# Macaron layer (MoE, causal attention, MoE): the mask of the exponents moves from TensorE to GpSimd, with a new static order of the steps

## The chip, the cores and the metric

The kernel runs on one core of a Trainium2 chip. The metric is the device time in microseconds (us) of one launch, and less is better. In the profile PE is TensorE (PEld its weight loads), DVE is VectorE, ACT is ScalarE, POOL is GpSimd and SP is SyncE, the engine that issues nearly all plain transfers here.

## The reference, cut to what matters

The input is 32 sequences of 256 tokens with 128 features, in float32. Three stages follow one another, and each adds to the residual x:

```python
x = x + 0.5 * ffn(layernorm(x))       # wave 1
x = x + attn(layernorm(x))            # wave 0
x = x + 0.5 * ffn(layernorm(x))       # wave 2, the same weights
# attn: 16 heads of width 8
scores = einsum('bhid,bhjd->bhij', Q, K) / sqrt(8)
scores = where(j > i, -inf, scores) - (i - j)      # causal, with a linear decay
out = softmax(scores) @ V ; out @ Wo.T + bo
# ffn: router with 8 experts, the two best with softmax gates, expert = relu(x W1 + b1) W2 + b2
```

## The kernel before, in words

The 8192 tokens are cut into 16 chunks of 512 (two sequences each), and all of x stays on the chip in `xres`. Every stage works chunk by chunk.

**Experts.** Chunks are put into groups (`GROUPS`, L39), three of wave 1 with 3, 4 and 8 chunks and three of wave 2 with 6, 5 and 3. A chunk is normalised (`ln_stats`, `ln_rstd`, `ln_apply`), transposed, routed and gated, and `prefix` works out a row for each token and chosen expert. POOL then scatters the 512 normalised tokens to DRAM with eight indirect DMAs (L796, step `scatter`). When all chunks of a group are there, SP clears the rows behind each expert's last token (`tails`, L688), and the group runs as tiles of 256 rows of one expert each: SP loads rows and weights (`tile_load`, L714 and L719), PE transposes (L1290), multiplies up (L1307) and down (L1315), ACT applies relu (L843), DVE adds the bias (L1136), SP stores. At the end of a group each of its chunks is gathered back with eight indirect DMAs on POOL (L810) and added into `xres` by DVE (`combine`, L1164). Three chunks, `DENSE` (wave 1 chunk 0, wave 2 chunks 14 and 15), skip all of that and run all eight experts over all tokens as 16 tiles each, whose weights SP loads in L695.

**Attention.** POOL adds the output bias to `xres` (`seed`, L820). PE projects q and k (L1261 to L1263), each is split into three bfloat16 pieces, written to DRAM (`bounce_out`, L750 and L753) and read back in a layout with two heads in the two halves of the partitions (`bounce_in`, tiles `q_st` and `k_st`). There are 16 *beats* a chunk, one for each pair of heads and each of the two sequences. A beat of maxima (`score_max`) is four matmuls of scores (L1369), then mask matmuls (L1270), and DVE takes the row maxima (L1210). The maxima are split into pieces and sent as further rows of `q_st` (`send_max`, `post_max`). A beat of exponents (`score_exp`) is four matmuls of transposed scores with the maximum already subtracted (L1394), then four mask matmuls (L1270 through `hide`, L1265), and ACT writes the exponentials to `prob` (L852). After every fourth beat of a chunk PE multiplies by V (`pv`, L1409, 32 small matmuls) and ACT copies the result. `prob` holds two such groups of four, so `score_exp` of the next but one group waits for `pv`. After 16 beats follow `normalise`, `transpose_o` and `project_o`.

**The mask.** Extra rows of `q_st` and `k_st` put -1e30 on the 64 x 64 block above the diagonal of each 128 x 128 block. What is left, the inside of the two diagonal 64 x 64 blocks, is masked by `hide`: matmuls that add -1e30 from a triangular table (`fmax_sb` for the maxima, `fexp_sb` for the exponents).

**What sets the order.** The program is one static list of steps, `SEQ`, and each engine walks it in order and issues its part. The function `schedule` makes the list when the program is built: it books the parts of each step on its engines with the durations in `PARTS` (L64), and of the steps that could begin within `SLACK` of the earliest it takes the one with the lowest turn (`turn_of`), which comes from the chunk number and the offsets in `DUE` (L84). The booked transfers only delay the step behind them: transfers don't queue behind each other in this model. Each engine is strictly in order, so a step that waits holds up all behind it on that engine.

Of the kernel before, what the change touches and what calls it, by code (L numbers as in the profile page):

```python
# [9 lines left out]
ALU = mybir.AluOpType  # L10
# [28 lines left out]
GROUPS = ((1, 1, (3, 4, 8)), (2, 0, (6, 5, 3)))  # L39
# [18 lines left out]
def last_of(g):  # L58
# [6 lines left out]
    "load_x": (("sp", 0.6), ("dma", 4.0)), "load_rest": (("sp", 1.8), ("dma", 3.0)), "load_rows": (("sp", 2.4), ("dma", 3.0)),  # L65
# [4 lines left out]
    "table": (("dve", 2.6),), "tails": (("sp", 6.5), ("dma", 2.2)),  # L70
    "tile_load": (("sp", 1.3), ("dma", 2.2)), "tile_x": (("pe", 0.45), ("act", 0.4)),
# [13 lines left out]
DUE = {"prepare": 80.3, "route_1": 124.5, "next_1": 0.0, "route_2": 19.5, "tiles_1": 30.7, "tiles_2": 0.0, "gather_1": 28.3, "gather_2": 18.2, "maxima": 33.9}  # L85
REACH, SLACK = 0.25, 0.05
# [3 lines left out]
def turn_of(s):  # L90

    kind = s[0]
    if kind in ("load_x", "load_rest", "load_rows"):
        return -100.0
    if kind in ("ln_stats", "ln_rstd", "ln_apply", "transpose_x", "route", "gate", "gate_end", "prefix", "scatter"):
        w, c = s[1], s[2]
        if w == 0:
            return 16 * c - DUE["prepare"]
        if w == 1:
            return -90.0 if c == 0 else 16 * FIRST_OF[GROUP_OF[1, c]] - DUE["route_1"] + DUE["next_1"] * (c - FIRST_OF[GROUP_OF[1, c]])  # L100
        return 16 * c + DUE["route_2"]
# [13 lines left out]
    if kind == "score_exp":  # L115
        return 16 * c + s[2]
# [7 lines left out]
def chains():  # L124
# [21 lines left out]
    for c in range(NC):  # L146
# [5 lines left out]
        rows.append([("score_exp", c, u) for u in range(BEATS)])  # L152
        rows.append([(k, c, g) for g in range(4) for k in ("pv", "take_pv")])
# [4 lines left out]
def schedule():  # L158


    ended, free = {}, {e: 0.0 for e in ("pe", "dve", "act", "pool", "sp")}
    seq, shared, tiles, banks, used, routed, found = [], [0.0], [], [], {}, [], []
# [10 lines left out]
    def after(s):  # L173

        kind, need = s[0], []
        if kind == "ln_stats":
# [4 lines left out]
            if w == 1:  # L181
                need.append((("load_x", c + s[3] - 1), "dma") if c >= 4 else None)
# [69 lines left out]
        elif kind in ("tile_x", "tile_up", "tile_down", "tile_store"):  # L252
            g, t = s[1:]
            if (g, t) not in tiles:
                return None
            m = tiles.index((g, t))
# [92 lines left out]
        elif kind == "pv":  # L349
            c, g = s[1:]  # L350
            need += [(("score_exp", c, 4 * g + 3), "act"), (("project_v", c), "dve")]
            need.append((("take_pv", c, g - 1), "act") if g else (("take_pv", c - 1, 3), "act") if c else None)
        elif kind == "take_pv":
# [22 lines left out]
    def begin(s):  # L376
        need = after(s)
        if need is None:
            return None
        t = free[PARTS[s[0]][0][0]]  # L380
        for other, part in need:
            if other not in ended:
                return None
            t = max(t, ended[other][part] + (REACH if part != PARTS[s[0]][0][0] else 0.0))
        return max(t, shared[0] + REACH) if s[0] in SHARED else t

    while True:
# [30 lines left out]
        if s[0] == "tile_load":  # L418
            tiles.append(s[1:])
        if s[0] in ("tile_x", "tile_up") and (s[0] == "tile_x" or s[1] in DENSE):  # L420
            bank = min(choices(s[1]), key=lambda b: bank_free(b))
            banks.append(bank)
            used[bank] = tiles.index(s[1:])
        seq.append(s)
    assert all(at[r] == len(row) for r, row in enumerate(rows)), [row[at[r]] for r, row in enumerate(rows) if at[r] < len(row)]
    number = {tile: m for m, tile in enumerate(tiles)}
# [33 lines left out]
def macaron_kernel(nc, x, wq, bq, wk, bk, wv, bv, wo, bo, wr, br, wall,  # L460
                   ident, ident_b, half_id, fine_max, fine_exp, before, ones, qrows, krows, enum, base, fulls, upto, turn, zeros,
# [4 lines left out]
    with ExitStack() as ctx:  # L466
# [25 lines left out]
        fexp_sb = sb("fexp_sb", [P, 2, 64], BF16)  # L492
# [146 lines left out]
        exp_done = sem("exp_done")  # L639
        o_zeroed = sem("o_zeroed")  # L640
# [852 lines left out]
```

## Time and profile before

| | us |
|---|---|
| three timed runs | 1300.62, 1301.18, 1292.21 (median 1300.62) |
| the profiled execution, its own time | 1300.55 |
| span in the profile, first to last instruction | 1298.8 |
| outside the span | 1.75 |
| PE, DVE, ACT, POOL busy | 1016.4, 832.3, 550.3, 519.4 |
| mean granted clock of TensorE | 0.88 |

Busy time is the time in which at least one recorded instruction of that engine runs. PE's is the union of pipelined matmuls, so it is no measure of how full the array is. POOL's 464 indirect DMAs each show a further 0.3 us before the next one starts, which isn't in its busy time. The granted clock is the share of 2.4 GHz: 1.00 is 2.4 GHz, 0.50 is 1.2 GHz.

### The profile page before, as it was taken

The numbers are of one execution on the slowest core, as the hardware profiler recorded it, in microseconds if no ns is written. First come the engines' busy times: TensorE is split into PE (matmuls) and PEld (weight loads), VectorE is DVE, ScalarE is ACT, GpSimd is POOL, SyncE is SP. The second block draws the span as 40 slices with busy tenths as digits, with TensorE's granted clock in tenths as the row PEclk, the third lists the DMA queues.
The fourth block names the chain that finished last, engine by engine and source line by source line (L and its number), as shares of the span: only waits on it lengthen the run. The fifth ranks groups of instructions, "written<-read, shape, count | busy, mean of one in ns | idle before, by whom it ended". The sixth has DMA issues, their size and how long they took to land.

```text
span 1298.8 us, 29284 instructions
## 1 busy us (share of the span) xinstructions
PE 1016.4 (78%) x10327; PEld 763.7 (59%) x10327; DVE 832.3 (64%) x3027; ACT 550.3 (42%) x1083; POOL 519.4 (40%) x527
## 2 busy tenths in 40 slices
PE   2678779796977999886679876788678789678887
PEld 1567567663755767664457654455347566356776
DVE  5487567685856887667455656888476345763255
ACT  1224237252542665634434434344345445443433
POOL 2355557536352142128513407632550222750042
PEclk9979899895988999987988887788668889788999
DMA  8656965747488756531797756260516984325874
GB/s 200 152 177 190 259 202 173 216 133 184 140 207 202 202 175 159 135 104 49 203 223 204 223 124 154 70 139 21 129 53 172 274 209 119 96 64 169 228 209 140
DMA packets 159157, 210.38 MB, mean 162 GB/s; under 512 B 22532, under 2 KB 120068, under 8 KB 157956
## 3 DMA queue, kind: packets, MB, share of 16 engines
q1 hardware_dynamic: 144164, 178.08, 52.4%
q0 software_dynamic: 14848, 30.44, 8.1%
q8 instruction: 83, 1.36, 0.4%
q14 instruction: 62, 0.51, 0.1%
HBM read 142.37 MB, written 72.35 MB: 165 GB/s over the span
## 4 chain that ended last, share of the span: by engine, by line
PE 37%; DMA 19%; issue 13%; SPq 10%; DVE 9%; POOL 8%; ACT 3%; POOLq 0%; ACTq 0%; DVEq 0%
PE tile_ps L1315 9%; PE tile_ps L1307 7%; DMA k_st<-zk 6%; POOL yg L810 5%; DMA xs_sb<-xs 5%; PE o_ps L1409 4%; DVE mx_raw L1210 3%; PE score_ps L1369 3%; POOL xs L796 2%; PE score_ps L1270 2%; ACT hid L843 2%; DMA yg<-ys,y_slots 2%; SPq L688 2%; DMA zk<-k_part 2%; DMA wt<-wall_dram 2%
## 5 line engine op out<-in xcount | busy, mean ns | idle before, releaser
L1210 DVE TENSOR_REDUCE mx_raw<-score_ps 128x6 f32<-128x768 f32 x256 | 244.3, 954 | 142.1 <-PE score_ps L1270 140.3
L796 POOL DMA_INDIRECT xs<-xn_r,slots x232 | 227.4, 980 | 245.4 <-DVE slots L1064 181.5
L810 POOL DMA_INDIRECT yg<-ys,y_slots x232 | 223.9, 965 | 202.1 <-DVE y_slots L1126 135.5
L852 ACT ACTIVATE prob<-score_ps 128x768 f32<-128x768 f32 x256 | 207.5, 811 | 197.8 <-PE score_ps L1270 185.0
L843 ACT ACTIVATE hid<-tile_ps,wt 128x256 f32<-128x256 f32 x344 | 144.5, 471 | 232.7 <-PE tile_ps L1307 231.6
L1315 PE MATMUL tile_ps<-wt,hid 128*128 128x128 f32 x1376 | 204.0, 295 | 16.1 <-ACT hid L843 12.8
L1315 PEld LDWEIGHTS tile_ps<-wt,hid 128*128 128x128 f32 x1376 | 178.4, 202 | 36.8 <-ACT hid L843 28.7
L1307 PE MATMUL tile_ps<-xf,wt 128*128 128x256 f32 x596 | 166.7, 406 | 2.9 <-DMA wt<-wall_dram 1.9
L1369 PE MATMUL score_ps<-k_st,q_st 52*128 52x128 bf16 (+1 forms) x1024 | 93.5, 264 | 90.2 <-DMA k_st<-zk 47.7
L1136 DVE TENSOR_TENSOR y_sb<-tile_ps,wt 128x256 f32<-128x256 f32 x172 | 72.5, 422 | 103.6 <-PE tile_ps L1315 99.8
L1409 PE MATMUL o_ps<-prob,v_st 128*9 128x256 f32 (+1 forms) x2048 | 122.1, 390 | 8.4 <-ACT prob L852 8.1
L787 POOL TENSOR_TENSOR rstd<-var_eps,minus_half 128x4 f32<-128x4 f32 x32 | 33.4, 1045 | 217.9 <-DVE var_eps L948 217.7
L1307 PEld LDWEIGHTS tile_ps<-xf,wt 128*128 128x128 f32 x596 | 108.1, 201 | 18.2 <-DMA wt<-wall_dram 2.9
L1369 PEld LDWEIGHTS score_ps<-k_st,q_st 52*128 52x128 bf16 x1024 | 30.4, 96 | 142.6 <-DVE mx_raw L1210 62.9
L1290 PE MATMUL tile_ps<-id_f,xs_sb 128*128 128x128 f32 x298 | 61.4, 299 | 62.8 <-DMA xs_sb<-xs 51.9
L1394 PE MATMUL score_ps<-q_st,k_st 55*128 55x256 bf16 (+1 forms) x1024 | 93.3, 264 | 19.7 <-ACT prob L852 19.4
L833 ACT ACTIVATE xf<-tile_ps 128x256 f32<-128x256 f32 x149 | 55.6, 385 | 117.4 <-PE tile_ps L1290 116.9
L1409 PEld LDWEIGHTS o_ps<-prob,v_st 128*9 128x9 f32 x2048 | 56.8, 102 | 63.2 <-issue 29.7
L1290 PEld LDWEIGHTS tile_ps<-id_f,xs_sb 128*128 128x128 f32 x298 | 38.0, 150 | 78.9 <-DMA xs_sb<-xs 55.9
L1164 DVE SCALAR_TENSOR_TENSOR xres<-yg,gates,xres 128x128 f32<-128x128 f32 x232 | 69.6, 361 | 20.7 <-DMA yg<-ys,y_slots 19.5
L1270 PE MATMUL score_ps<-fexp_sb,half_sb 64*128 64x128 bf16 x1024 | 77.3, 232 | 0.0
L1270 PE MATMUL score_ps<-fmax_sb,half_sb 64*128 64x128 bf16 x1024 | 76.6, 230 | 0.0
(144 smaller groups left out, 1460.1 us busy)
## 6 DMA issues: line engine op xcount, KB each, us to landing
wt<-wall_dram SPq DMA_DIRECT2D x206, 321.0 KB
xs_sb<-xs SPq DMA_DIRECT2D x158, 128.0 KB
ys<-y_sb SPq DMA_DIRECT2D x158, 128.0 KB
q_st<-zq SPq DMA_DIRECT2D x32, 384.0 KB, 7.1
k_st<-zk SPq DMA_DIRECT2D x32, 384.0 KB, 10.8
xs<-zeros_dram SPq DMA_DIRECT2D x54, 128.0 KB, 2.6
zq<-q_part SPq DMA_DIRECT2D x16, 384.0 KB
zk<-k_part SPq DMA_DIRECT2D x16, 384.0 KB
```

What stands on the lines that cost most here:

```text
L796: nc.gpsimd.indirect_dma_start(out=xs[g], out_offset=bass.IndirectOffsetOnAxis(ap=slots[:, n % R_BUFS, a * TT + tt:a * TT + tt + 1], axis= ...
L810: nc.gpsimd.indirect_dma_start(out=yg[:, n % 2, a, tt, :], out_offset=None, in_=ys[g], in_offset=bass.IndirectOffsetOnAxis(ap=y_slots[:, n ...
L843: nc.scalar.activation(hid[:, m % T_BUFS, j, :], tile_bank[BANK[m]][:, j, :], ACT.Relu, bias=wt[:, m % W_BUFS, W_B1 + j:W_B1 + j + 1]).the ...
L852: nc.scalar.activation(prob[:, h:h + 2, b, :, :].rearrange("p h s n -> p h (s n)"), score_ps[:, 2:4, 0:3 * P], ACT.Exp).then_inc(exp_done, 1)
L1210: nc.vector.tensor_reduce(out=mx_raw[:, b, pair, :, :], in_=score_ps[:, 0:2, 0:3 * P].rearrange("p a (s n) -> p a s n", n=P), op=ALU.max, ...
L1270: last = mm(blocks[:, 0:3:2, 64 * k:64 * k + 64], half_sb[rows, k, :], fine[rows, :, :], start=False, stop=k == 1)
L1290: last = tr(tile_bank[BANK[m]][:, 0, k * P:(k + 1) * P], xs_sb[:, n % X_BUFS, k, :], id_f[:, :])
L1307: last = mm(tile_bank[BANK[m]][:, j, :], wt[:, m % W_BUFS, W_1 + j * P:W_1 + (j + 1) * P], x_in, start=True, stop=True)
L1315: last = mm(tile_bank[BANK[m]][:, 0, k * D:(k + 1) * D], hid[:, m % T_BUFS, j, k * P:(k + 1) * P], wt[:, m % W_BUFS, W_2 + j * D:W_2 + (j ...
L1369: mm(score_ps[:, a, cols], q[rows, pair, i0:i0 + P], k[rows, pair, b * T:i0 + P], start=i == 0, stop=False)
L1394: mm(score_ps[:, 2 + a, cols], k[rows, pair, j0:j0 + P], q[rows, pair, j0:(b + 1) * T], start=j == 0, stop=False)
L1409: last = mm(o_ps[32 * hh:32 * hh + HD + 1, b * T + j * P:(b + 1) * T], v_st[c % 3][:, 2 * b + j, h, :], p, start=j == 0, stop=j == 1)
```

## The change

1. **Mask of the exponents.** `score_exp` no longer calls `hide`, so PE runs four matmuls in a beat where it ran eight; the table `fexp_sb` and its load are gone. A new step `cut` on POOL follows each beat: two `affine_select` instructions, one for each head of the pair, each over the two diagonal 128 x 128 blocks in `prob` (128 partitions x 256 float32 elements, in place), which put zero above the diagonal. `pv` waits for `cut` instead of ACT's exponential. The mask of the maxima stays on PE.
2. **Groups of wave 2**: 7, 5 and 2 chunks instead of 6, 5 and 3. The number of tiles stays 206.
3. **Durations and offsets of the scheduler**: longer transfers, a beat of exponents booked at 0.34 us of PE instead of 0.62, `cut` booked at 1.1 us of POOL, other values of `DUE`, and the loads of x spread out instead of all first.

```diff
-GROUPS = ((1, 1, (3, 4, 8)), (2, 0, (6, 5, 3)))
+GROUPS = ((1, 1, (3, 4, 8)), (2, 0, (7, 5, 2)))
...
-    "load_x": (("sp", 0.6), ("dma", 4.0)), "load_rest": (("sp", 1.8), ("dma", 3.0)), "load_rows": (("sp", 2.4), ("dma", 3.0)),
+    "load_x": (("sp", 0.6), ("dma", 5.0)), "load_rest": (("sp", 1.8), ("dma", 4.0)), "load_rows": (("sp", 2.4), ("dma", 7.0)),
...
-    "project_v": (("pe", 1.0), ("dve", 1.15)), "bounce_out": (("sp", 3.6), ("dma", 3.0)), "bounce_in": (("sp", 2.2), ("dma", 4.0)),
+    "project_v": (("pe", 1.0), ("dve", 1.15)), "bounce_out": (("sp", 3.6), ("dma", 5.0)), "bounce_in": (("sp", 2.2), ("dma", 10.0)),
...
-    "post_max": (("sp", 3.3), ("dma", 2.2)), "score_exp": (("pe", 0.62), ("act", 0.82)), "pv": (("pe", 1.55),),
-    "take_pv": (("act", 0.6),), "normalise": (("pe", 0.65), ("dve", 0.55)), "transpose_o": (("pe", 0.65), ("act", 0.65)),
+    "post_max": (("sp", 3.3), ("dma", 2.2)), "score_exp": (("pe", 0.34), ("act", 0.82)), "pv": (("pe", 1.55),),
+    "cut": (("pool", 1.1),), "take_pv": (("act", 0.6),), "normalise": (("pe", 0.65), ("dve", 0.55)), "transpose_o": (("pe", 0.65), ("act", 0.65)),
...
-DUE = {"prepare": 80.3, "route_1": 124.5, "next_1": 0.0, "route_2": 19.5, "tiles_1": 30.7, "tiles_2": 0.0, "gather_1": 28.3, "gather_2": 18.2, "maxima": 33.9}
+DUE = {"prepare": 77.9, "route_1": 174.9, "next_1": 6.3, "route_2": 24.9, "tiles_1": 74.3, "tiles_2": 0.0, "gather_1": 36.2, "gather_2": 176.9, "maxima": 15.6}
...
-    if kind in ("load_x", "load_rest", "load_rows"):
-        return -100.0
+    if kind == "load_x":
+        return 16.0 * s[1] - 160.0
+    if kind in ("load_rest", "load_rows"):
+        return -80.0
...
+        rows.append([("cut", c, u) for u in range(BEATS)])
...
+                if s[0] == "cut":
+                    c, u = s[1:]
+                    first, b = 2 * (u // 2) % 8, u % 2
+                    pool.wait_ge(exp_done, BEATS * c + u + 1)
+                    for h in (first, first + 1):
+                        diagonal = prob[:, h, b, 0:3:2, :]
+                        last = nc.gpsimd.affine_select(diagonal, diagonal, [[0, 2], [1, P]], ALU.is_ge, 0.0, base=0,
+                                                       channel_multiplier=-1)
+                    last.then_inc(cut, 1)
...
-                            mm(score_ps[:, 2 + a, cols], k[rows, pair, j0:j0 + P], q[rows, pair, j0:(b + 1) * T],
-                               start=j == 0, stop=False)
-                    for a in range(2):
-                        last = hide(score_ps[:, 2 + a, 0:3 * P], a, fexp_sb)
+                            last = mm(score_ps[:, 2 + a, cols], k[rows, pair, j0:j0 + P],
+                                      q[rows, pair, j0:(b + 1) * T], start=j == 0, stop=j == 1)
...
-                    pe.wait_ge(exp_done, BEATS * c + 4 * g + 4)
+                    pe.wait_ge(cut, BEATS * c + 4 * g + 4)
```

What the new numbers do to the order, at the three places that the prediction speaks of. Lines of the changed kernel are 17 to 26 higher than those of the kernel before for the same instruction.

**The start, SP's queue.** `wt` are expert weights of the dense chunk 0, `xres` are chunks of x, `q_st` and `k_st` get their constant rows. Before, the twelve loads of x (chunks 4 to 15) and eleven tables stand ahead of these rows:

```order
L670 DMA fexp_sb<-fine_exp_dram 128x128
L677 DMA q_st<-qrows_dram 16x4096 x2
L677 DMA k_st<-krows_dram 16x4096 x2
L677 DMA q_st<-qrows_dram 16x4096 x2
L677 DMA k_st<-krows_dram 16x4096 x2
L677 DMA q_st<-qrows_dram 16x4096 x2
L677 DMA k_st<-krows_dram 16x4096 x2
L695 DMA wt<-wall_dram 128x642 x16
```

Now, straight behind the first tables:

```order
L678 DMA xs<-zeros_dram 16x2048 x6
L689 DMA xres<-x_dram 128x4x128
L712 DMA wt<-wall_dram 128x642 x4
L689 DMA xres<-x_dram 128x4x128
L687 DMA o_t<-wq_dram 128x128
```

The first four weight loads moved ahead of eleven of the twelve loads of x and of all constant rows.

**A group of beats and its product with V, PE's queue** (chunk 11, heads 12 to 15). `q_st,k_st` are the scores of the exponents, `k_st,q_st` those of the maxima, `o_t` belongs to `normalise`, `xt_r` to `route`. Before:

```order
L1394 MATMUL score_ps<-q_st,k_st 128x256 x2
L1394 MATMUL score_ps<-q_st,k_st 128x128 x2
L1270 MATMUL score_ps<-fexp_sb,half_sb 128x2x64 x4
L1417 MATMUL shared_ps<-id_f,o_t 128x128 x4
L1369 MATMUL score_ps<-k_st,q_st 128x128 x2
L1369 MATMUL score_ps<-k_st,q_st 128x256 x2
L1270 MATMUL score_ps<-fmax_sb,half_sb 128x2x64 x4
L1409 MATMUL o_ps<-prob,v_st 9x256 x4
```

Now:

```order
L1420 MATMUL score_ps<-q_st,k_st 128x256 x2
L1420 MATMUL score_ps<-q_st,k_st 128x128 x2
L1395 MATMUL score_ps<-k_st,q_st 128x128 x2
L1395 MATMUL score_ps<-k_st,q_st 128x256 x2
L1296 MATMUL score_ps<-fmax_sb,half_sb 128x2x64 x4
L1356 MATMUL shared_ps<-wr_sb,xt_r 128x8 x4
L1420 MATMUL score_ps<-q_st,k_st 128x256 x2
L1420 MATMUL score_ps<-q_st,k_st 128x128 x2
L1395 MATMUL score_ps<-k_st,q_st 128x128 x2
L1395 MATMUL score_ps<-k_st,q_st 128x256 x2
L1296 MATMUL score_ps<-fmax_sb,half_sb 128x2x64 x4
L1433 MATMUL o_ps<-prob,v_st 9x256 x4
```

The four `fexp_sb` matmuls are gone, and more steps stand between the last beat of a group and its `pv`: over the 64 groups the median number of PE steps there was 2 and is now 6.

**The last scatters, POOL's queue.** `xs<-xn_r` are scatters (8 a chunk), `yg<-ys` gathers, `rstd` layer norms, `xres<-xres,bo_bc` the seed. Before, from the scatter of wave 2 chunk 11 to the last one, chunk 13:

```order
L796 DMA xs<-xn_r,slots 14592x128 x8
L787 TENSOR_TENSOR rstd<-var_eps,minus_half 128x4
L796 DMA xs<-xn_r,slots 14592x128 x8
L810 DMA yg<-ys,y_slots 128x128 x40
L787 TENSOR_TENSOR rstd<-var_eps,minus_half 128x4 x2
L796 DMA xs<-xn_r,slots 14592x128 x8
```

Now, from chunk 12 to chunk 13:

```order
L813 DMA xs<-xn_r,slots 10496x128 x8
L838 AFFINE_SELECT prob<-prob 128x2x128 x4
L827 DMA yg<-ys,y_slots 128x128 x2
L838 AFFINE_SELECT prob<-prob 128x2x128 x2
L827 DMA yg<-ys,y_slots 128x128 x6
L838 AFFINE_SELECT prob<-prob 128x2x128 x2
L827 DMA yg<-ys,y_slots 128x128 x10
L838 AFFINE_SELECT prob<-prob 128x2x128 x4
L804 TENSOR_TENSOR rstd<-var_eps,minus_half 128x4
L838 AFFINE_SELECT prob<-prob 128x2x128 x12
L813 DMA xs<-xn_r,slots 10496x128 x8
```

Forty gathers stood ahead of the last scatter, now there are 18 with 24 selects, mixed.

One more thing of the order is not seen in a single queue, the room that the list gives to a reload of q and k. This is the number of PE steps between `bounce_in` of a chunk and the first `score_max` that reads it, chunks 0 to 15:

```
before   8  9  5  7 43 45 44 10  7 73 52 39 22  6 10 65
now     13  9 39 42 61 83 41 42 40  6 33 77 46 62 39 63
```

## Rows read from the trace of the kernel before

**Rows 1.** The page: busy time by engine.
```profile
PE 1016.4 (78%) x10327; PEld 763.7 (59%) x10327; DVE 832.3 (64%) x3027; ACT 550.3 (42%) x1083; POOL 519.4 (40%) x527
```

**Rows 2.** The page: the chain that ended last, by engine.
```profile
PE 37%; DMA 19%; issue 13%; SPq 10%; DVE 9%; POOL 8%; ACT 3%; POOLq 0%; ACTq 0%; DVEq 0%
```

**Rows 3.** Busy time by stretch: length, engines, granted clock, DMA share, GB/s.
```profile
42.00:185.00 143.00, 115.71 (x797) 98.02 (x797) 98.60 (x476) 48.40 (x123) 79.83 (x77) 0.89 0.69 194
185.00:1170.00 985.00, 786.59 (x8835) 570.61 (x8830) 660.46 (x2235) 451.83 (x837) 406.54 (x412) 0.86 0.59 153
1170.00:1298.80 128.80, 104.87 (x673) 88.73 (x671) 53.46 (x188) 46.73 (x118) 24.27 (x25) 0.96 0.64 185
...
802.00:975.00 173.00, 126.17 (x1717) 79.88 (x1718) 126.56 (x410) 73.87 (x109) 85.59 (x87) 0.79 0.38 89
...
1092.00:1170.00 78.00, 59.63 (x752) 38.62 (x749) 56.58 (x221) 36.37 (x56) 47.97 (x50) 0.82 0.30 86
```

**Rows 4.** Waits of PE: us in total, times, longest.
```profile
PE tile_ps L1290 <- DMA xs_sb<-xs: 51.9, 14, 7.3
PE score_ps L1369 <- DMA k_st<-zk: 47.7, 7, 9.5
...
PE o_ps L1409 <- ACT prob L852: 8.1, 10, 1.1
```

**Rows 5.** ACT's exponentials from 801.7 us: ns min/median/max, first and last start us.
```profile
L852 ACT ACTIVATE prob<-score_ps x65: 783/811/813, 801.7 to 975.4; 128x768 f32<-128x768 f32 x65
```

**Rows 6.** Groups of instructions: the mask matmuls of the exponents.
```profile
L1270 PE MATMUL score_ps<-fexp_sb,half_sb 64*128 64x128 bf16 x1024 | 77.3, 232 | 0.0
```

**Rows 7.** Timeline, a beat of exponents on PE, at 1.2 GHz and at 2.4 GHz.
```profile
887.00 0.53 PE L1394 MATMUL score_ps<-q_st,k_st 55*128 55x256 bf16 x4
887.32 0.42 PE L1270 MATMUL score_ps<-fexp_sb,half_sb 64*128 64x128 bf16 x4
...
891.55 0.33 PE L1394 MATMUL score_ps<-q_st,k_st 55*128 55x256 bf16 x4
891.72 0.27 PE L1270 MATMUL score_ps<-fexp_sb,half_sb 64*128 64x128 bf16 x4
```

**Rows 8.** Timeline, PE at the start and SP's first weight loads.
```profile
29.54 1.12 PE L1323 MATMUL shared_ps<-id_f,xn_r 128*128 128x128 f32 x4 [0.28 <-DVE logit L992]
41.91 3.78 PE L1307 MATMUL tile_ps<-q_f,wt 128*128 128x256 f32 x8 [11.25 <-DMA wt<-wall_dram]
```

**Rows 9.** Timeline of POOL near the end.
```profile
1097.05 0.98 POOL L810 DMA_INDIRECT yg<-ys,y_slots  x1 [24.10 <-DVE y_slots L1126]
...
1147.04 1.06 POOL L787 TENSOR_TENSOR rstd<-var_eps,minus_half 128x4 f32<-128x4 f32 x1
...
1157.10 1.05 POOL L796 DMA_INDIRECT xs<-xn_r,slots  x1 [3.14 <-DVE slots L1064]
```

**Rows 10.** Groups of POOL: busy us and mean ns of one, idle before.
```profile
L796 POOL DMA_INDIRECT xs<-xn_r,slots x232 | 227.4, 980 | 245.4 <-DVE slots L1064 181.5 <-issue 61.8 <-DMA ys<-y_sb 1.2
...
L820 POOL TENSOR_TENSOR xres<-xres,bo_bc 128x512 f32<-128x512 f32 x16 | 20.5, 1279 | 65.4 <-DVE xn L966 63.5 <-DMA ys<-y_sb 1.8
...
L768 POOL MEMSET hid<- 128x2048 f32 x1 | 1.8, 1805 | 0.3 <-POOLq L1480 0.3
```

**Rows 11.** One line on DVE: duration ns min/median/max.
```profile
L1164 DVE SCALAR_TENSOR_TENSOR xres<-yg,gates,xres x232: 334/345/2131, 199.1 to 1281.9; 128x128 f32<-128x128 f32 x116
```

**Rows 12.** Timeline of DVE beside the seed on POOL, two places.
```profile
459.73 1.80 DVE L984 CAST xa_hi<-xt 128x512 fp32r<-128x512 f32 x1
459.96 1.27 POOL L820 TENSOR_TENSOR xres<-xres,bo_bc 128x512 f32<-128x512 f32 x1
...
608.86 2.73 DVE L1164 SCALAR_TENSOR_TENSOR xres<-yg,gates,xres 128x128 f32<-128x128 f32 x3
609.55 1.28 POOL L820 TENSOR_TENSOR xres<-xres,bo_bc 128x512 f32<-128x512 f32 x1
```

**Rows 13.** Groups of DVE: the cast of x.
```profile
L984 DVE CAST xa_hi<-xt 128x512 fp32r<-128x512 f32 x16 | 8.2, 515 | 0.0
```

More of the change, by code:

```diff
@@ L114, in turn_of @@
         return 16 * c - DUE["maxima"] + 8 * s[2]
-    if kind == "score_exp":
+    if kind in ("score_exp", "cut"):
         return 16 * c + s[2]
@@ L181, in after @@
             if w == 1:
-                need.append((("load_x", c + s[3] - 1), "dma") if c >= 4 else None)
+                need += [(("load_x", k), "dma") for k in range(max(c, 4), c + s[3])]
             if w == 2:
@@ L253, in after @@
             g, t = s[1:]
-            if (g, t) not in tiles:
+            if (g, t) not in number:
                 return None
-            m = tiles.index((g, t))
+            m = number[g, t]
             if kind in ("tile_x", "tile_up"):
@@ L350, in after @@
             c, g = s[1:]
-            need += [(("score_exp", c, 4 * g + 3), "act"), (("project_v", c), "dve")]
+            need += [(("cut", c, 4 * g + 3), "pool"), (("project_v", c), "dve")]
             need.append((("take_pv", c, g - 1), "act") if g else (("take_pv", c - 1, 3), "act") if c else None)
+        elif kind == "cut":
+            c, u = s[1:]
+            need.append((("score_exp", c, u), "act"))
+            need.append((("cut", c, u - 1), "pool") if u else (("cut", c - 1, BEATS - 1), "pool") if c else None)
         elif kind == "take_pv":
@@ L376, in begin @@
     def begin(s):
[L377 to L382, printed above, removed]
-                return None
-            t = max(t, ended[other][part] + (REACH if part != PARTS[s[0]][0][0] else 0.0))
+        engine = PARTS[s[0]][0][0]
+        if s not in known:
+            if s in missing and missing[s] not in ended:
+                return None
+            need = after(s)
+            if need is None:
+                return None
+            t = 0.0
+            for other, part in need:
+                if other not in ended:
+                    missing[s] = other
+                    return None
+                t = max(t, ended[other][part] + (REACH if part != engine else 0.0))
+            if s[0] in ("ln_apply", "tile_load", "tile_x", "tile_up", "find"):
+                return max(t, free[engine])
+            known[s] = t
+        t = max(known[s], free[engine])
         return max(t, shared[0] + REACH) if s[0] in SHARED else t
@@ L418, in schedule @@
         if s[0] == "tile_load":
+            number[s[1:]] = len(tiles)
             tiles.append(s[1:])
@@ L422, in schedule @@
             banks.append(bank)
-            used[bank] = tiles.index(s[1:])
+            used[bank] = number[s[1:]]
         seq.append(s)
     assert all(at[r] == len(row) for r, row in enumerate(rows)), [row[at[r]] for r, row in enumerate(rows) if at[r] < len(row)]
-    number = {tile: m for m, tile in enumerate(tiles)}
     return [(s[0], number[s[1:]]) if s[0].startswith("tile_") else s for s in seq], tiles, banks
@@ L639, in macaron_kernel @@
         exp_done = sem("exp_done")
+        cut = sem("cut")
         o_zeroed = sem("o_zeroed")
@@ L642, in macaron_kernel @@
         o_copied = sem("o_copied")
[L644 removed]
+        ROUTER_LOADS, REST_LOADS = 10, 11
         block = ctx.enter_context(nc.Block())
```

17 lines of the change are left out of this document (8 added, 9 removed).

## The prediction

> **What bounds the kernel now.** I read the page's busy times first [rows 1]. PE is the fullest engine (1016 of 1299 us), DVE has 832 and POOL 519, to which come the 0.3 us behind each of the 464 indirect DMAs (61.8 us of "issue" at 204 of the scatters [rows 10]): 519 + 139 = 658. The chain of waits [rows 2] names PE in 37%, transfers in 19%, DVE in 9% and POOL in 8%, with 13% "issue". So no engine bounds the whole. The windows [rows 3] cut the run at the first exponential (185 us) and the last (1170 us). PE is idle for 27 us of the first stretch shown, 198 of the second, 24 of the third, and for nearly all of the first 42 us. Stretches without tiles are the worst: from 802 to 975 us, 64 beats [rows 5], so 43 us a chunk, PE and DVE are both busy for only 73% of the time. PE's waits [rows 4] give two transfers as the largest items, 51.9 us for rows of tiles and 47.7 us for reloads of k, while it hardly waits for the exponentials before `pv` (8.1 us).
>
> **The sum, made against the profiled execution's own time, 1300.6 us** (span 1298.8 and 1.8 around it, which is also the median of the three timed runs to 0.1 us).
>
> *a. Mask matmuls of the exponents gone: -45 us.* There are 256 beats with four each. The group's busy time is 77.3 us [rows 6], but that isn't what they cost, because they overlap the four matmuls ahead of them. In [rows 7] at 2.4 GHz the beat ends at 891.72 + 0.27 = 891.99, and without them at 891.55 + 0.33 = 891.88, 0.11 us earlier. At 1.2 GHz it is 887.32 + 0.42 = 887.74 against 887.53, 0.21 us. So the bounds are 0.11 x 256 = 28 us and the whole 77 us. I take 0.175 us a beat, near the ends of the beats, since those are what ACT waits for: 45 us.
>
> *b. The start: -20 us.* PE has finished routing at 30 us and then waits to 41.9 us for the first expert weights [rows 8], which stand behind twelve loads of x and the constant rows in SP's queue. Now they stand behind one. The statistics of chunks 4 to 7 also leave the front of DVE's list, and routing begins earlier with it. The gain is between 0 (if scatters or x limit the stage) and 25 us. PE was busy for 116 of the 143 us that follow [rows 3], so most of a shift of this front survives: 20.
>
> *c. Reloads of k and q with room: -38 us.* Before, eight chunks had at most ten PE steps between reload and use, and PE waited in seven places, 47.7 us [rows 4]. Now two chunks have fewer than ten (chunks 1 and 9) and the rest 13 or more. Between 0 and 60 us (the upper end takes some of the 51.9 us for rows of tiles with it, which come through the same queue). Six of the eight go: 47.7 x 6/8 = 36, with a little of the other, 38.
>
> *d. Gathers ahead of the last scatter: -15 us.* From 1097.05 to 1147.04 us POOL issues forty gathers, and the layer norm and the scatter of the last routed chunk stand behind them (1157.1) [rows 9], and with them the last group's tiles. PE is idle for 18.4 of the 78 us there [rows 3]. The new list has 18 gathers there and a full group of tiles beside them. Between 0 and 18; I take 15. The last group is two chunks rather than three, so after the last exponential only 29 dense tiles are left instead of 47 tiles; that moves PE's work and doesn't remove it, so I give it nothing by itself.
>
> *e. The selects as a new step ahead of `pv`: +20 us.* The trace has no select. From below: POOL's memset writes 2048 elements in 1.81 us, 0.88 ns each, so 256 elements take at least 0.23 us. From above: the seed with two inputs takes 1.279 us for 512 [rows 10], 2.5 ns each, so 0.64 us for 256. The pair of a beat is between 0.46 and 1.28 us; I take 1.1 us, near the seed's row, because it is an instruction that reads and writes as that one does. That is 282 us more on POOL, to 658 + 282 = 940. A group's `pv` now waits for ACT, then for POOL to reach its fourth pair. What stands ahead on POOL can be indirect DMAs (0.98 and 0.3 us each), layer norms that wait for DVE, or scatters that wait for slots (181.5 us of such waits before [rows 10]). The median of six PE steps instead of two between beat and `pv` is room for some 3 us, which covers a pair and one indirect DMA. Below: 0, if the room always does. Above: 64 groups x 1.28 = 82 us. I take 20, one late group in four.
>
> *f. DVE held by POOL: +40 us.* This is the cost that the scheduler doesn't book. The addition into `xres` has a median of 0.345 us and once takes 2.131 [rows 11]; at 608.86 us three of them take 2.73 us while the seed runs on POOL, and at 459.73 us a cast takes 1.80 instead of 0.515 [rows 12, 13]. In both places DVE goes on when the seed ends. Seven of the sixteen seeds hold DVE in this way, 9 us in all (1.8 and 1.3 of it in these rows), on 20.5 us of seeds. At the same rate 282 us of selects would hold DVE for 282 x 9/20.5 = 125 us, to 957 in all. That is the upper bound on the end of the kernel; the lower is 0. Many selects run while DVE takes maxima out of PSUM, and DVE has waits to absorb a hold. I take a third, 40 us.
>
> On this there is a rule in the Trainium skill, "SBUF — State Buffer", section "Who interferes with whom": a DVE instruction with two SBUF inputs, or one that uses both ports for a copy or cast, and a GpSimd instruction that reads SBUF take a port pair from one another for a whole instruction, while reductions never do. By this rule the trace agrees in the casts and additions of rows 11 and 12. It speaks against the change, and would also put holds on POOL, which no row here shows.
>
> The skill also prices the select otherwise: "GPSIMD Engine Reference", section "3.1 Elementwise — side-by-side cycle accounting", has 512 elements in 769 ns for the best one-input loops. An estimate from that page is 0.77 us a pair, 197 us in all, and the sum would be some 15 us lower; no trace here shows it.
>
> Sum: 1300.6 - 45 - 20 - 38 - 15 + 20 + 40 = 1242.6 us, so 1243.
>
> **The rivals.**
>
> *A. POOL decides, and the kernel becomes slower: 1357 us.* In a stretch without tiles a chunk needs on POOL 16 pairs of selects, eight scatters and eight gathers at 1.28 us (20.5) and 3.4 us of layer norms and seed: 23.9 + 32s, with s the time of one select. At s = 0.55 that is 41.5 us, just under the 43 us that such a chunk takes now. At s = 1.0, with both instructions waiting for DVE or for each other, it is 56. The list has some 8.8 chunks' beats without tiles (72 beats and 69), so 8.8 x 13 = 114 us onto 1243: 1357. It is slower than before from 8.8 x (23.9 + 32s - 43) = 58, s = 0.80 us. For it: the near tie at 0.55, and the holds of rows 12. Against: the seed's row, per element, gives 0.64 at most.
>
> *B. The new order fills the holes as it was laid out and the holds stay off the path: 1175 us.* Then e. and f. are 20 together, c. is 60, b. 22 and d. 18: 1300.6 - 45 - 22 - 60 - 18 + 20 = 1175.6. For it: 99.6 us of PE's idle time is for two kinds of transfers [rows 4], and PE is idle 283 us in all. Against: the list still models no queue of transfers, and DVE and PE hold each other in stretches without tiles.
>
> *C. The gains and the new waits cancel: 1293 us.* Masks off give 28, the start 15, and c. and d. return elsewhere because DVE and POOL are now as full as PE (957, 940 and 1016 - 45 = 971 us), +35: 1300.6 - 28 - 15 + 35 = 1293. For it: three engines that wait for one another in order, where there was one fullest. Against: it needs both e. and f. near their upper halves.
>
> **How the numbers follow.** Forecast 56%, A 13%, B 19%, C 12%. The forecast's own range is 1205 to 1282, from e. and f. at half and at double and c. at half. The range takes B's time nearly in and goes half the way to A's, with its milder forms: 1178 to 1318. About 1% (13 us) is what a measurement of this kernel can tell from no change. Faster by over 1% is under 1287.6: all of B and nine tenths of the forecast and a little of C, 0.73. Within 1%: most of C and an edge of the forecast, 0.12. Slower: A and the rest of C, 0.15.
>
> **What would show each step right or wrong.** a.: a beat of exponents on PE is about 0.33 us long at 2.4 GHz, and PE's busy time falls by 25 to 77 us, to 940 to 990. b.: the first expert matmul begins before 25 us, and the first exponential before 175. c.: PE's waits for k fall from 47.7 to about 12. d.: no block of more than 20 gathers ahead of the last scatter in time, and under 90 us from the last exponential to the end. e.: the select's mean duration is near 0.55 us, and PE waits for POOL before `pv` for about 20 us. f.: additions, casts and layer norms on DVE have longer means, and DVE's busy time rises above 832 by 50 to 125 us. The prediction is wrong if the select takes 0.8 us or more, if PE's total wait for transfers stays near 100 us, or if DVE's busy time doesn't move.

## The result and the profile after

The changed kernel takes 1243.14 us (median of four runs, 1241.05 to 1245.52) against 1300.9 us for the kernel before: a ratio of 0.957, 95% interval 0.952 to 0.962. The prediction was 1243. The ratios here and below leave out the few executions in which the same kernel ran in a slower state with a lower granted clock; the medians in us take in all. As the experiments show, the total is right and the sum under it is not: its parts are wrong by 22 to 56 us and cancel, which is luck.

The profiled execution took 1245.52 us, span 1243.8, mean granted clock 0.879 (before 0.880). The page of the changed kernel: busy time by engine, and the chain that ended last.

```profile
PE 987.6 (79%) x9303; PEld 723.1 (58%) x9303; DVE 856.3 (69%) x3027; ACT 548.1 (44%) x1083; POOL 717.3 (58%) x1039
...
PE 28%; DVE 16%; POOL 14%; SPq 13%; issue 13%; DMA 12%; ACT 3%; POOLq 0%; ACTq 0%; DVEq 0%
```

Against [rows 1], PE has 1024 matmuls less but only 28.8 us less to do, DVE 24 us more, POOL 198 us more. In the chain [rows 2] PE went from 37% to 28%, DVE from 9 to 16 and POOL from 8 to 14. The windows of the changed kernel, cut at the first and the last exponential:

```profile
42.00:206.00 164.00, 130.07 (x856) 110.67 (x856) 113.07 (x604) 53.85 (x140) 98.36 (x95) 0.84 0.69 199
206.00:1166.30 960.30, 774.73 (x7919) 542.82 (x7918) 671.22 (x2109) 460.11 (x866) 576.53 (x892) 0.88 0.62 162
1166.30:1243.80 77.50, 64.38 (x436) 55.16 (x436) 50.88 (x183) 27.00 (x63) 28.58 (x33) 0.97 0.57 170
```

The last stretch has shrunk from 128.8 [rows 3] to 77.5 us, the first has grown. The waits of PE in the changed kernel (us in total, times, longest), to be held against [rows 4]:

```profile
PE score_ps L1395 <- DVE mx_raw L1236: 36.3, 52, 4.7
PE tile_ps L1316 <- DVE y_sb L1162: 36.0, 18, 10.1
PE tile_ps L1316 <- DMA xs_sb<-xs: 30.3, 9, 9.0
...
PE o_ps L1433 <- POOL prob L838: 11.2, 12, 2.3
...
PE score_ps L1395 <- DMA k_st<-zk: 2.8, 1, 2.8
```

The wait for k has all but gone (47.7 to 2.8), and that for rows of tiles fell from 51.9 to 30.3. The second row has grown, PE behind DVE's addition of a tile's result. Before it was

```profile
PE tile_ps L1290 <- DVE y_sb L1136: 10.7, 3, 8.0
```

DVE's own waits tell one thing that this addition was late for: the store of an earlier tile's result out of the same buffer, a transfer that SP issues (before, this took 2.3 us, once).

```profile
DVE y_sb L1162 <- DMA ys<-y_sb: 47.6, 14, 10.1
```

The select among the groups of POOL in the changed kernel (busy us and mean ns of one, idle before):

```profile
L838 POOL TENSOR_SCALAR_AFFINE_SELECT prob<-prob 128x256 f32<-128x256 f32 x512 | 199.6, 420 | 188.4 <-ACT prob L878 180.5 <-DMA ys<-y_sb 6.9
```

and its durations there (ns min/median/max, first and last start us):

```profile
L838 POOL TENSOR_SCALAR_AFFINE_SELECT prob<-prob x512: 396/406/926, 245.5 to 1168.8; 128x256 f32<-128x256 f32 x171
```

A select takes 0.42 us, not the 0.55 that I assumed, and POOL waits 180.5 us for ACT: it has room. All 512 together are some 7 us over their median, so POOL is hardly held in them. The timeline of the changed kernel at the start, PE on its two expert blocks:

```profile
17.06 2.05 PE L1333 MATMUL tile_ps<-q_f,wt 128*128 128x256 f32 x4
...
42.86 2.08 PE L1333 MATMUL tile_ps<-q_f,wt 128*128 128x256 f32 x4 [10.84 <-DMA wt<-wall_dram]
```

The first expert matmul comes 25 us earlier than in [rows 8], and then the same wait stands 1 us later than before: SP issues the constants, the constant rows and eight loads of x between the two blocks of weights. And the place where DVE is held longest in the changed kernel, a timeline of DVE and POOL:

```profile
627.53 5.92 DVE L1190 SCALAR_TENSOR_TENSOR xres<-yg,gates,xres 128x128 f32<-128x128 f32 x4
...
627.94 5.10 POOL L838 TENSOR_SCALAR_AFFINE_SELECT prob<-prob 128x256 f32<-128x256 f32 x14
```

Of these four additions one takes 4.99 us, where the median is 0.346. Fourteen selects in a row, started every 0.36 us, let DVE in only when the last of them had begun. So a hold can last much longer than one select. It rarely does: of the 232 additions 26 took over 1.25 times the median, and 24 of these stayed under 0.71 us. The longest hold of a normalisation (`xn`) is this one, with six selects in a row:

```profile
561.59 2.26 POOL L838 TENSOR_SCALAR_AFFINE_SELECT prob<-prob 128x256 f32<-128x256 f32 x6
561.68 2.25 DVE L992 TENSOR_SCALAR xn<-xres,mv,rstd 128x128 f32<-128x128 f32 x4
```

The first of the four takes 1.11 us where the median is 0.34, and ends 1.06 us ahead of the row.

### The profile page after: what moved, and what is told of

It is laid out like the page before. It is cut to its first block, busy times and chain, and to the rows that moved or that the text cites. A ratio compares the mean times of both kernels' runs of the same rounds, so it can differ in the third digit from the quotient of the medians.

```text
span 1243.8 us, 27747 instructions
## 1 busy us (share of the span) xinstructions
PE 987.6 (79%) x9303; PEld 723.1 (58%) x9303; DVE 856.3 (69%) x3027; ACT 548.1 (44%) x1083; POOL 717.3 (58%) x1039
## 4 chain that ended last, share of the span: by engine, by line
PE 28%; DVE 16%; POOL 14%; SPq 13%; issue 13%; DMA 12%; ACT 3%; POOLq 0%; ACTq 0%; DVEq 0%
POOL xs L813 6%; PE o_ps L1433 5%; PE tile_ps L1341 5%; POOL yg L827 5%; PE tile_ps L1333 5%; DVE mx_raw L1236 4%; DMA ys<-y_sb 4%; DMA xs_sb<-xs 4%; POOL prob L838 3%; SPq L759 3%; DMA xs<-xn_r,slots 2%; PE score_ps L1395 2%; SPq L705 2%; ACT hid L869 1%; DVE xres L1190 1%
## 5 line engine op out<-in xcount | busy, mean ns | idle before, releaser
L838 POOL TENSOR_SCALAR_AFFINE_SELECT prob<-prob 128x256 f32<-128x256 f32 x512 | 199.6, 420 | 188.4 <-ACT prob L878 180.5
L1341 PE MATMUL tile_ps<-wt,hid 128*128 128x128 f32 x1376 | 200.9, 292 | 13.2 <-ACT hid L869 11.4
L1433 PE MATMUL o_ps<-prob,v_st 128*9 128x256 f32 (+1 forms) x2048 | 123.1, 393 | 12.3 <-POOL prob L838 11.2
L1395 PE MATMUL score_ps<-k_st,q_st 52*128 52x128 bf16 (+1 forms) x1024 | 95.3, 269 | 40.7 <-DVE mx_raw L1236 36.3
L1190 DVE SCALAR_TENSOR_TENSOR xres<-yg,gates,xres 128x128 f32<-128x128 f32 x232 | 75.5, 386 | 24.4 <-DMA yg<-ys,y_slots 23.3
L1296 PE MATMUL score_ps<-fmax_sb,half_sb 64*128 64x128 bf16 x1024 | 78.7, 236 | 0.0
```

What stands on the lines that cost most here:

```text
L838: last = nc.gpsimd.affine_select(diagonal, diagonal, [[0, 2], [1, P]], ALU.is_ge, 0.0, base=0, channel_multiplier=-1)
L1341: last = mm(tile_bank[BANK[m]][:, 0, k * D:(k + 1) * D], hid[:, m % T_BUFS, j, k * P:(k + 1) * P], wt[:, m % W_BUFS, W_2 + j * D:W_2 + (j ...
L1395: mm(score_ps[:, a, cols], q[rows, pair, i0:i0 + P], k[rows, pair, b * T:i0 + P], start=i == 0, stop=False)
L1433: last = mm(o_ps[32 * hh:32 * hh + HD + 1, b * T + j * P:(b + 1) * T], v_st[c % 3][:, 2 * b + j, h, :], p, start=j == 0, stop=j == 1)
```

## The experiments

Ratios are to the kernel before on the same chip, with 95% intervals. To compare across chips I turn them into us by 1300.9; the differences between two kernels then have an uncertainty of some 8 to 13 us.

**Which half of the change pays.** The first kernel has the new order and the old mask, without the `cut` step's code:

```diff
-                    for h in (first, first + 1):
-                        diagonal = prob[:, h, b, 0:3:2, :]
-                        last = nc.gpsimd.affine_select(...)
...
+                    for a in range(2):
+                        last = hide(score_ps[:, 2 + a, 0:3 * P], a, fexp_sb)
...
-                    pe.wait_ge(cut, BEATS * c + 4 * g + 4)
+                    pe.wait_ge(exp_done, BEATS * c + 4 * g + 4)
```

> The changed kernel's order of work, groups and constants of the scheduler, but the mask of the exponents stays on PE as before (four small matmuls a beat, one constant more to load) and POOL has no selects. It separates the order from the mask. My theory now: moving the mask has saved PE only the 29 us by which its busy time fell, and has cost about as much in waits and holds of DVE, so this kernel is near the changed one: 1243 + 29 (up to 45) - 25 = 1247 to 1263 us, I take 1255. By the terms on record (masks -45, selects as a step +20, DVE held +40) it would be faster than the changed kernel by 15 us: 1228. Rival 1, the whole gain is the order's: 1243 within 5. Rival 2, the room that the missing mask matmuls gave PE is what paid: 1290 or more.

Measured: 1198.87 us (1187.04 to 1205.21), ratio 0.9195 (0.912 to 0.927). All four numbers on record missed it: the order alone is worth 105 us (98 by the medians, which the later expectations go by), some 10 either way, and the moved mask takes 49 of them back. This kernel beats both the one before and the changed one. Its busy time by engine, from the page:

```profile
PE 981.4 (82%) x10327; PEld 747.5 (62%) x10327; DVE 823.4 (69%) x3027; ACT 550.9 (46%) x1083; POOL 520.3 (43%) x527
```

and its waits of PE (us in total, times, longest):

```profile
PE tile_ps L1307 <- DVE y_sb L1153: 32.1, 16, 8.4
PE tile_ps L1307 <- DMA xs_sb<-xs: 30.1, 7, 7.6
PE score_ps L1386 <- DVE mx_raw L1227: 24.6, 41, 2.2
```

With all the mask matmuls in it PE is busy for 6 us *less* than in the changed kernel. The mean granted clock is 0.912 against 0.879.

The opposite kernel has the old order, and a `cut` behind every beat, with the changed kernel's code for it on POOL:

```diff
+SEQ = [x for s in SEQ for x in ((s, ("cut",) + s[1:]) if s[0] == "score_exp" else (s,))]
...
-                    for a in range(2):
-                        last = hide(score_ps[:, 2 + a, 0:3 * P], a, fexp_sb)
...
-                    pe.wait_ge(exp_done, BEATS * c + 4 * g + 4)
+                    pe.wait_ge(cut, BEATS * c + 4 * g + 4)
```

> The kernel before, with its own order, groups and scheduler, but the selects on POOL in place of the mask matmuls, each pair put on POOL's list straight behind the place of its beat. It separates the mask from the order. My theory: there the room between a beat and pv is about two PE steps, and POOL's list has blocks of up to forty gathers into which selects must be squeezed, so pv waits for POOL more than in the changed kernel; 1285 to 1330 us, I take 1300 (no gain: -29 of PE's work, +25 of holds and waits, and whatever the short room adds). Rival, the mask alone brings most of the gain: 1255 or less.

Measured: 1392.39 us, ratio 1.0725 (1.064 to 1.082): slower by 94 us, outside my range. The first row of PE's waits says where:

```profile
PE o_ps L1418 <- POOL prob L823: 101.0, 38, 7.7
```

**The mask split in two.** Next the changed kernel without the selects (`pv` waits for `exp_done`), and the old order without mask matmuls and without selects. Both leave out the inner mask of the exponents.

> The changed kernel with the selects left out and pv waiting for the exponentials instead: exponents above the diagonal inside the 64-wide diagonal pieces are not masked at all, so that part of the computation is missing. It gives the price of terms e and f together (selects as a step, DVE held). My theory now, from DVE's busy time (+24 us) and PE's waits for POOL (11 us): about 25 us faster than the changed kernel, 1218. By the terms on record: 60 us faster, 1183. Rival, selects lie beside other work for nothing: 1240 within 4.

> The kernel before, its own order, without the mask matmuls of the exponents and without selects: the mask inside the 64-wide diagonal pieces is left out. With the mask-only kernel (1392.4 us) it splits the +96 us into what leaving PE gives and what the selects cost. By term a on record: 1297 - 45 = 1252, so that the selects cost 140 in the old order. If, as in the new order, taking the mask off PE is worth nothing: 1297 within 10, selects 95.

Measured: 1205.51 us, ratio 0.9279 (0.923 to 0.933), between my two numbers, and 1298.34 us, ratio 0.9976 (0.995 to 1.000), which is the second case. So the selects cost 38 us in the new order and 97 in the old; and taking the mask off PE gains 3 us in the old order (0 to 7) and loses 11 in the new (the intervals overlap, so no loss is shown). PE's freed time shows on the page of the old order without the mask:

```profile
PE 1001.0 (77%) x9303; PEld 729.0 (56%) x9303; DVE 832.2 (64%) x3027; ACT 548.2 (42%) x1083; POOL 519.2 (40%) x527
```

A group of 77.3 us [rows 6] has left and PE is busy for 15.4 us less, and idle for 17 more. ACT's wait for the beats is the quantity on which term a rested. In the kernel before (us in total, times, longest):

```profile
ACT prob L852 <- PE score_ps L1270: 185.0, 133, 11.2
```

and in its order without the masks:

```profile
ACT prob L852 <- PE score_ps L1394: 193.6, 138, 12.5
```

The beats are shorter, and ACT waits no less for them. In the new order it is the same: 115.5 us with the masks on PE, 112.8 without masks and selects. A stretch of 200 us in two kernels with one order, first the order-only kernel:

```profile
780.00:980.00 200.00, 165.76 (x2265) 113.75 (x2265) 164.74 (x542) 103.47 (x168) 94.75 (x95) 0.91 0.55 136
```

and without masks and selects:

```profile
780.00:980.00 200.00, 163.86 (x1929) 105.90 (x1933) 162.40 (x540) 102.51 (x167) 89.79 (x92) 0.85 0.56 135
```

DVE and ACT do nearly the same work in these 200 us, POOL 5 us less. PE is almost equally busy with 336 matmuls fewer (300 of them the masks), and the granted clock went from 0.91 to 0.85: more of its time is at 1.2 GHz, less at 2.4. These 200 us show it strongest; from 206 to 1100 us PE's busy time goes from 751.8 to 737.4 and the clock from 0.92 to 0.89. From the other side, with each mask given twice:

```diff
+                        hide(score_ps[:, 2 + a, 0:3 * P], a, fexp_sb, end=False)
                         last = hide(score_ps[:, 2 + a, 0:3 * P], a, fexp_sb)
```

> The order-only kernel (mask of the exponents on PE, new order; 1198.9 us) with the four mask matmuls of a beat of exponents given twice, which changes no value of the result that survives. It measures what such matmuls cost in this order, from the other side: with them 1198.9, without them and without selects 1205.5. Theory 1, term a as on record (0.175 us a beat): +45, 1244. Theory 2, PE's work there lies in time that PE would wait anyway, and more columns keep its granted clock up (0.912 with the masks, 0.890 without): 1199 within 10, and a clock of 0.91 to 0.94.

Measured: 1214.6 us, ratio 0.9328 (0.927 to 0.938), clock 0.915: +17 us for a second set, some 12 either way, 0.07 us a beat. That is between the theories, nearer to the second. No cost is shown of the first set, some is of the second. And the masks of the maxima, taken off the changed kernel:

> The changed kernel, but the fine mask matmuls of the maxima go too (four small ones a beat): the row maximum is then taken over the later keys of its own 64-wide piece as well, which shifts the exponents and leaves the softmax the same, since the select zeroes those exponentials. Nothing moves to another engine. If PE's work between DVE's maxima is on the path as the exponents' masks were, PE's busy time falls by 29 us and the time by 15 to 35: 1218. Rival, DVE and the transfers set the stretches in which the maxima are taken, and the masks there are hidden: 1238 to 1245.

Measured: 1241.73 us, ratio 0.9564 (0.952 to 0.961): the rival, nothing. The group that left had 78.7 us; in the profiled executions PE's busy time fell by 8 (to 979.5) and the mean clock from 0.879 to 0.855. That profile is the slowest of five runs (1255.44 us); the other four have clocks of 0.864 to 0.872, those of the changed kernel 0.879 to 0.883. No masks were worth taking off PE here.

**What the selects cost.** Half as many more, placed on pieces where they change nothing:

```diff
+                    middle = prob[:, first:first + 2, b, 1, :]
+                    nc.gpsimd.affine_select(middle, middle, [[0, 2], [1, P]], ALU.is_ge, 0.0, base=P, ...)
```

> The changed kernel with a third select a beat, 256 elements in place over two pieces that lie wholly below the diagonal, so that it changes nothing: 256 more of 0.42 us, 107 us more on POOL, all ahead of pv. If POOL is near the limit (busy 717 us and some 150 us of gaps at indirect DMAs) and holds DVE, the time rises by 20 to 60 us; I take +30: 1273. By the terms on record (e and f were 60 us for 512 selects, so half as many more give half of it) also +30. Rival, POOL has room and the select holds nobody: 1243 to 1250.

Measured: 1280.43 us, ratio 0.9873 (0.983 to 0.992): +39 us, some 8 either way, where 30 was expected. DVE's busy time rose again, from 856.3 to 887.6, and PE's wait for POOL tripled:

```profile
PE o_ps L1435 <- POOL prob L841: 35.3, 22, 3.1
```

So 256 more cost as much as the first 512: the cost is no fixed price an instruction. Why it grows isn't shown. PE's wait for POOL before `pv` is 24 us of it, and POOL's rows are longer here, three selects a beat. The longest hold is longer too, an addition beside 21 selects in a row:

```profile
L1192 DVE SCALAR_TENSOR_TENSOR xres<-yg,gates,xres x232: 336/346/7522, 216.8 to 1248.7; 128x128 f32<-128x128 f32 x116
```

Then memsets in the place of the selects:

```diff
-                        last = nc.gpsimd.affine_select(diagonal, diagonal, ...)
+                        last = nc.gpsimd.memset(prob[:, h, b, :, :], 1.0)
```

> The changed kernel with each select replaced by a memset of 128x384 elements that writes ones over the two heads' exponentials of the beat, in the same place and order: it takes POOL about as long (0.42 us) but reads nothing. Left out: the exponentials and their mask, attention becomes a plain mean. It separates the hold on DVE from POOL's time. If a select holds DVE because it reads SBUF, DVE's busy time falls back from 856 to about 832 us and the time by some 10 to 15 us: 1230. If DVE is held by any instruction of POOL, or not at all, both stay as they are: 1243 within 4.

Measured: 1239.99 us, ratio 0.9549 (0.950 to 0.959). DVE's busy time stayed at 857.6: the theory that reading SBUF is what makes POOL's instructions hold DVE falls, as far as the total goes. A place in its timeline:

```profile
910.63 2.43 DVE L972 TENSOR_SCALAR var_eps<-mv 128x4 f32<-128x4 f32 x1
...
910.80 2.24 POOL L837 MEMSET prob<- 128x384 f32 x6
```

An instruction with a median of 0.17 us ends with the row of six memsets. By kind it is not all one: I counted, from the trace, the additions into `xres` that took over 1.25 times their median. There are 26 of 232 in the kernel with the selects (9.3 us over the median) and 5 in the one with the memsets (3.6 us). Of these 5 one stands beside the seed and four behind the held instruction just shown. The layer norm's normalisations (`xn`, `xn_r`) go from 6.3 us over the median to 15.7. The Trainium skill, "SBUF — State Buffer", section "Who interferes with whom", says that a two-input DVE instruction contends only with a GpSimd instruction that reads SBUF, one in the two-port modes with any. The trace agrees in the additions, 26 and 5, none of the 5 held by a memset itself.

**Where the order's gain is.** Four kernels, each with one part of the order set back. Two are made from the changed kernel: the first has all loads of x, constants and rows at the head of SP's list, the second the old durations of the transfers of k and q.

> The changed kernel with all loads of x, the rest of the constants and the constant rows at the head of SP's queue, as before the change; all else in the new order. It tests term b. In the changed kernel the first expert matmul comes 25 us earlier, but PE then waits again until 42.9 us, and the first exponential is at 206 us. My theory now: the earlier start is worth only some 6 us, and this kernel takes 1249. By the term on record (-20): 1263. Rival, the loads that now stand between cost as much as they gave: 1243 within 4.

> The changed kernel, its scheduler given the old durations of the transfers of k and q out and back (3.0 and 4.0 us in place of 5.0 and 10.0); all else the same. It tests term c: the wait of PE for k was 47.7 us before and is 2.8 now. If the booked durations are what gives the reloads room, PE waits for k again by 20 to 45 us and the time rises by 15 to 38: 1265. Rival, the other edits moved the reloads too and the durations alone do little: k waits under 15 us, 1243 within 6.

Measured: 1253.34 us, ratio 0.9659 (0.961 to 0.971), so the start is worth 12 us, some 9 either way, between 6 and the 20 on record; and 1240.32 us, ratio 0.9576 (0.953 to 0.962), so these durations are worth nothing, within 8 us. PE's wait for k does come back from 2.8 to 10.8 us, but the waits for DVE's tile additions fall from 36.0 to 14.7 and those for its maxima rise from 36.3 to 49.3. The other two are made from the order-only kernel, with the old groups (the diff) and with the old values of `DUE`:

```diff
-GROUPS = ((1, 1, (3, 4, 8)), (2, 0, (7, 5, 2)))
+GROUPS = ((1, 1, (3, 4, 8)), (2, 0, (6, 5, 3)))
```

> The order-only kernel (1198.9 us, groups of 7, 5 and 2 chunks in the second layer) with the groups of before (6, 5, 3), the scheduler otherwise new. The new order as a whole is worth 98 us. By term d on record (15 us, from the last group and the gathers ahead of the last scatter): 1214. Rival 1, the groups carry much of the order's gain, since 47 tiles instead of 29 are left for the time after the last exponential: 1230 or more. Rival 2, they carry nothing: 1199 within 6.

> The order-only kernel (1198.9 us) with the table of due times of before (routing of layer 1 due 124.5 instead of 174.9 ahead, tiles of layer 1 30.7 instead of 74.3, gathers of layer 2 18.2 instead of 176.9, maxima 33.9 instead of 15.6), all else new. If the due times carry most of the order's 98 us, the time goes to 1250 to 1300; if the transfers' durations and the loads of x do, it stays at 1199 to 1215. I expect the first, 1255, with PE's waits for rows of tiles back from 30 to about 50 us.

Measured: 1222.94 us, ratio 0.9385 (0.932 to 0.945), so the groups carry 25 us (12 to 38), more than the 15 of the record and less than the first rival's bound. And 1345.59 us, ratio 1.0326 (1.025 to 1.040): with the old due times the new scheduler is worse than the kernel before, by 147 us against the order-only kernel. It is slower as I expected, but by far more than the 1250 to 1300 on record, and the detail was wrong: the wait for rows of tiles did not return (22.1 us). The largest wait is now that of routing's transposes for the layer norm on DVE:

```profile
PE shared_ps L1340 <- DVE xn_r L983: 87.3, 6, 43.7
```

The longest, 43.7 us, ends at 1221.14 us, with the last exponential still to come at 1242.0. The due times belong to the durations and groups that they are used with; so this run shows that of the parts set back they matter most, not how much of the 105 us is theirs. The start and the groups account for 12 and 25 of the 105; which entries bring the rest, some 68 us, stays open.

## Why the prediction was right in the total and wrong in the sum

| term | on record | measured |
|---|---|---|
| a. masks off PE | -45 | no gain shown (-3 in the old order, +11 with some 12 either way in the new) |
| b. start | -20 | -12, some 9 either way |
| c. reloads with room | -38 | none of it from the booked durations |
| d. groups, gathers | -15 | -25, some 13 either way (groups) |
| b to d, the order as a whole | -73 | -105 |
| e and f, selects | +60 | +38 |
| sum | -58 | -56 (with a at +11) |

*a failed.* I read in [rows 7] that a beat ends 0.11 or 0.21 us earlier and took that as the price, "since those are what ACT waits for", multiplied by 256. I had measured when the beats end and not how often that is what ACT's next start hangs on: without the masks ACT waits 193.6 us for the beats, with them 185.0. Before the change it waited ahead of 133 of the 256 beats, 1.4 us each time: for PE to come to a beat, more than for the last 0.1 us of it. What the runs show in place of the gain is that PE's freed time turned into idle time and a lower granted clock (0.880 to 0.859, 0.912 to 0.890, 0.879 to 0.855 in three pairs of profiled executions; in each pair all other runs lie apart in the same way). How much of the missing gain is the clock and how much was slack I can't separate: both come with the same edit. The lower bound of my range, 28 us, was no lower bound. "PE's busy time falls by 25 to 77 us" was met (28.8) and misled: with the mask back on PE in the same order it is 981.4.

*b was right in mechanism and too large.* The first expert matmul was under 25 us, as said; the first exponential came at 205.9 us, not before 175, since the list puts more tiles ahead of it (60 matmuls that transpose their rows, before 46) and the same weights are late again at 42.86. I priced the shift of the front and not the next wait in the same queue.

*c was right in its sign in the profile and wrong in its cause.* The wait for k went, from 47.7 to 2.8 us, beyond the forecast of 12. But with the old durations booked it is only 10.8 and the time is the same. The rest of the new order did it, and which entry of it the runs don't tell: in none of the four kernels with a part set back is the wait above those 10.8 us. The due times, which I had left unpriced, are the part without which the order's gain is lost, in the one run that sets them back. So b to d are mis-sized as a sum: the order brought 105 us where I had 73.

*d was right and somewhat small.* Eighteen gathers stand ahead of the last scatter's block, as the list said, the block of the last eight scatters starts at 1083.1 us, before at 1157.1 [rows 9], and from the last exponential to the end it is 77.5 us, under 90. Most of these 74 us is that the whole kernel is shorter: counted from the end, the block comes 19 us earlier. I had given the shorter last group nothing; the groups together measure 25, and the gathers weren't tested by themselves.

*e and f together were too large, 60 for 38, and not in the way that I split them.* The select is 0.42 us and not 0.55; PE waits 11.2 us for POOL before `pv` where I had 20. DVE's busy time rose by 24 us (by 33 against the order-only kernel), under the 50 to 125 forecast, though additions, casts and layer norms did get longer (means of 386, 619 and 389 ns, before 361, 515 and 346). The rate taken from the seed was too high; I think because most selects run beside DVE instructions that aren't held, such as the maxima (952 ns on average, before 954). The run without selects shows what they cost together; how the 38 us divide between e and f stays open, because the memsets didn't take the hold away. In the old order the same selects cost 97: DVE's extra busy time is the same there (33 us), and what differs is PE's wait ahead of `pv`: 101.0 us against 11.2, where without selects the old order has 7.7 (for ACT). I put those selects straight behind their beats; another place in POOL's list wasn't tried. So the selects cost less in the new order, and the new order pays more without them.

*The range* of 1205 to 1282 doesn't come out of the terms that I named for it: e and f at half give 1213, at double 1303.

The rivals: A needed 0.80 us a select and didn't come about. The mask-only kernel is slower than the one before, as A has it, and by PE's wait for POOL, but with selects of 0.42 us and POOL busy for 719 of 1396 us. That speaks for their place in the order as the cause and not for POOL's load. B's size of the order's gain (100 from b, c and d) was nearly what the order gives. C took the bound of 28 for a, and even that was too much.

## What to carry to other kernels

Before pricing work taken off an engine, remove it in thought and ask who waits at its end; here taking away 77 us of matmuls brought no gain, and moving them to POOL cost 49. When a change does two things, run each alone: a total that comes out as expected says little of its parts. An instruction's duration isn't its price: 512 selects cost 38 us in one order and 97 in another, and 256 more cost 39. Look at what waits at their end, and give the consumer room in the order before giving the engine more work.

## What the runs showed of the hardware

- With fewer matmuls in the same order the granted clock fell each time, and PE's busy time by less than the group's: 1024 matmuls of 78.7 us less brought 8 us less.
- A DVE instruction can be held for a whole unbroken row of POOL's instructions: additions took 4.99 us beside fourteen selects and 7.52 us beside 21, a `TENSOR_SCALAR` 2.43 us beside six memsets, which read nothing. Beside selects most holds are short: 24 of the 26 held additions of the changed kernel stayed under 0.71 us.
- Selects in a row start every 0.36 us though each is recorded with 0.40 to 0.42. An indirect DMA that follows one starts after a gap of 0.16 us in the changed kernel's timeline, and 0.30 us behind another indirect DMA.
